# Layer 0's operands laid out on 128 partitions instead of 117, its loads cut at multiples of 16 rows

**Trace summary.** One profiled execution on the slowest core, in us unless ns is written; L12 is line 12 of the kernel. 1 busy time (PEld: TensorE's weight loads), 2 busy tenths in 40 slices (PEclk: granted clock), 3 DMA queues, 4 the chain that ended last, 5 costly groups with the idle time before them and its releaser, 6 DMA issues.

```text
span 1299.9 us, 13930 instructions
## 1 busy us (share of the span) xinstructions
PE 1229.8 (95%) x3892; PEld 727.0 (56%) x3892; DVE 1074.2 (83%) x630; ACT 625.3 (48%) x610; POOL 974.2 (75%) x484
## 2 busy tenths in 40 slices
PE   2769999999999999999999999999999999999999
PEld 1436555555556555556565555555555555655655
DVE  1659889888888988898889888888888888898882
ACT  1325445445545544455554445454544544554473
POOL 6278887787888887887888777798787778874440
PEclk9879999999999999999999999999999999999999
DMA  7946787666678766666787666678666667876610
GB/s 177 225 109 189 207 225 197 184 172 185 182 215 226 208 189 190 182 191 178 222 226 200 185 176 184 174 215 225 200 188 181 172 191 204 226 212 184 184 29 1
DMA packets 70222, 240.74 MB, mean 185 GB/s; under 512 B 16891, under 2 KB 33819, under 8 KB 50086
## 3 DMA queue, kind: packets, MB, share of 16 engines
q1 hardware_dynamic: 59974, 238.01, 65.3%
q0 software_dynamic: 10240, 2.64, 2.3%
HBM read 236.71 MB, written 3.87 MB: 185 GB/s over the span
## 4 chain that ended last, share of the span: by engine, by line
DMA 32%; issue 19%; PE 18%; DVE 12%; SPq 11%; POOL 5%; ACT 1%; DVEq 0%; ACTq 0%; POOLq 0%
DMA x_rot<-x_rows 17%; DMA x_spread<-x_rows 15%; DVE prod L485 11%; SPq L394 8%; PE ps L648 7%; POOL pool_lo L279 3%; POOL gathered L293 3%; PE ps L653 2%; PE ps L655 2%; PE ps L654 2%; DVE own_lo L493 2%; SPq L381 1%; SPq L377 1%; SPq L390 1%; PE ps L638 0%
## 5 line engine op out<-in xcount | busy, mean ns | idle before, releaser
L485 DVE TENSOR_TENSOR prod<-x_spread,ps 128x2048 f32<-128x2048 f32 (+1 forms) x352 | 719.5, 2089 | 102.3 <-DMA x_spread<-x_rows 66.3
L279 POOL TENSOR_TENSOR pool_lo<-prod,pool_hi 128x2048 fp32r<-128x2048 f32 x128 | 585.9, 4577 | 202.7 <-ACT pool_hi L749 202.1
L648 PE MATMUL ps<-prod,w_sb 128*128 128x512 f32 (+1 forms) x1408 | 640.1, 599 | 28.9 <-DVE prod L485 28.5
L648 PEld LDWEIGHTS ps<-prod,w_sb 128*128 128x128 f32 (+1 forms) x1408 | 265.0, 191 | 315.9 <-issue 262.8
L749 ACT ACTIVATE pool_hi<-prod 128x2048 fp32r<-128x2048 f32 x128 | 245.1, 1915 | 374.0 <-DVE prod L485 373.8
L293 POOL DMA_INDIRECT gathered<-table,rows_sb x320 | 338.6, 1058 | 84.9 <-issue 76.8
L653 PE MATMUL ps<-pool_lo,w_hi 128*128 128x512 f32 x512 | 235.3, 460 | 11.6 <-POOL pool_lo L279 11.6
L655 PE MATMUL ps<-pool_hi,w_hi 128*128 128x512 f32 x512 | 201.4, 393 | 0.0
L654 PE MATMUL ps<-pool_hi,w_lo 128*128 128x512 f32 x512 | 200.8, 392 | 0.0
L485 DVE TENSOR_TENSOR prod<-x_rot,ps 117x1536 f32<-117x1536 f32 x64 | 128.7, 2020 | 57.6 <-DMA x_rot<-x_rows 51.8
L749 ACT ACTIVATE own_hi<-prod 117x1536 fp32r<-117x1536 f32 x64 | 108.9, 1701 | 108.5 <-DVE prod L485 108.5
(11 more groups left out here) (57 smaller groups left out, 509.9 us busy)
## 6 DMA issues: line engine op xcount, KB each, us to landing
x_spread<-x_rows SPq DMA_DIRECT2D x288, 256.0 KB, 8.7
x_spread<-x_rows SPq DMA_DIRECT2D x128, 512.0 KB, 8.0
x_rot<-x_rows SPq DMA_DIRECT2D x32, 936.0 KB
x_rot<-x_rows SPq DMA_DIRECT2D x32, 702.0 KB
x_spread<-x_rows SPq DMA_DIRECT2D x32, 384.0 KB
x_spread<-x_rows SPq DMA_DIRECT2D x64, 192.0 KB
x_rep<-x_rows SPq DMA_DIRECT2D x32, 234.0 KB
gathered<-table,rows_sb POOLq DMA_INDIRECT x320, 2.9
```

The costliest lines, as they stand in the source:

```text
L279: nc.gpsimd.tensor_tensor(pool_lo[:, i, 0:end - first, :], prod[:, slot(t, unit), 0:end - first, :], pool_hi[:, i, 0:end - first, :].bitca ...
L485: last = nc.vector.tensor_tensor(prod[0:rows, slot(t, unit), c - first:c - first + m, :], left(rows, c, m), right(rows, c, m), ALU.mult)
L648: mm = nc.tensor.matmul(out_ps, w_native[rows, c - native_first, :], prod[rows, slot(t, unit), c - first, :], start=begin, stop=finish)
```

**Starting point.**

| | before |
|---|---|
| median of 3 runs | 1296.92 us |
| profiled execution, time | 1301.74 us |
| profiled execution, span | 1299.9 us |
| TensorE matmul busy | 1229.8 us (95%) |
| VectorE busy | 1074.2 us (83%) |
| GpSimd busy | 974.2 us (75%) |
| ScalarE busy | 625.3 us (48%) |
| mean granted TensorE clock | 0.989 |
| main DMA queue, share of 16 engines | 65.3%, 238.01 MB |

**Reference program.**

```
e = stack([tbl_f[ids[:, f]] for f in range(39)], axis=1)      # (1024, 39, 16)
x0 = xk = e
for idx, (W, b) in enumerate([(w0, b0), (w1, b1), (w2, b2)]):  # w0: (39, 39, 128), w1, w2: (39, 64, 128)
    z = relu(einsum('bhd,bkd,hks->bsd', x0, xk, W) + b[None, :, None])
    if idx != 2:
        xk = z[:, :64, :]; direct.append(z[:, 64:, :])
    else:
        direct.append(z)
z = sum(concatenate(direct, axis=1), axis=-1)                  # (1024, 256)
h = relu(concatenate([z, dense_ctx], axis=1) @ W_top1 + b_top1)
y = relu(h @ W_top2 + b_top2) @ W_top3
```

**Change tried.** The 39 fields are cut in two. The first 32 (`FRONT`) keep three groups of seven shifts each, on partitions 0 to 95. The last 7 go on partitions 96 to 127 (`BACK`): partition 96+j holds field 32+j (of the doubled rows), and all of these 32 partitions hold the same seven rows 32 to 38 as `x0_rot`, so that the pairs differ by which field the partition has. The weights are laid out to match, with zeros where no pair belongs. `x0_rep`, and each unit of `x0_rot`, is now loaded by two transfers (96 and 32 rows) in place of one of 117. Of the gathered rows 80 instead of 64 are written twice. VectorE, ScalarE and TensorE work on 128 partitions in layer 0 in place of 117; their instructions and columns stay as they were.

```diff
-C0_ROWS = [GP] * C0
+C0_ROWS = [P] * C0
+FRONT = FIELDS - C0
+BACK = slice(GROUPS * FRONT, P)
+BACK_ROWS = P - GROUPS * FRONT
+AGAIN = -(-(FRONT + BACK_ROWS - FIELDS) * SAMPLES // SLOTS)
...
             def write_x0(tile, half):
...
-                sp.dma_start(x0_rows(tile, 0, [[n, HALF], [FIELDS * TILE, 2], [1, n]]),
-                             gathered[0:HALF, half, :].unsqueeze(1).to_broadcast([HALF, 2, n])).then_inc(x0_written[half], 16)
-                sp.dma_start(x0_rows(tile, HALF * n, [[n, FULL - HALF], [1, n]]), gathered[HALF:FULL, half, :]
+                sp.dma_start(x0_rows(tile, 0, [[n, AGAIN], [FIELDS * TILE, 2], [1, n]]),
+                             gathered[0:AGAIN, half, :].unsqueeze(1).to_broadcast([AGAIN, 2, n])
+                             ).then_inc(x0_written[half], 16)
+                sp.dma_start(x0_rows(tile, AGAIN * n, [[n, FULL - AGAIN], [1, n]]), gathered[AGAIN:FULL, half, :]
                              ).then_inc(x0_written[half], 16)
...
             def load_rotations(t):
 
-                sp.dma_start(x0_rep[:, :], x0_rows(t, 0, [[TILE, FIELDS], [0, GROUPS], [1, TILE]])
+                sp.dma_start(x0_rep[0:BACK.start, :], x0_rows(t, 0, [[TILE, FRONT], [0, GROUPS], [1, TILE]])
+                             ).then_inc(rep_loaded, 16)
+                sp.dma_start(x0_rep[BACK, :], x0_rows(t, FRONT * TILE, [[TILE, BACK_ROWS], [1, TILE]])
                              ).then_inc(rep_loaded, 16)
                 for unit in ("0a", "0b"):
                     _, c, end = UNITS[unit]
-                    sp.dma_start(x0_rot[:, c:end, :],
-                                 x0_rows(t, c * TILE, [[TILE, FIELDS], [C0 * TILE, GROUPS], [1, (end - c) * TILE]])
+                    n = (end - c) * TILE
+                    sp.dma_start(x0_rot[0:BACK.start, c:end, :],
+                                 x0_rows(t, c * TILE, [[TILE, FRONT], [C0 * TILE, GROUPS], [1, n]])
+                                 ).then_inc(rot_loaded[unit], 16)
+                    sp.dma_start(x0_rot[BACK, c:end, :], x0_rows(t, (FRONT + c) * TILE, [[0, BACK_ROWS], [1, n]])
                                  ).then_inc(rot_loaded[unit], 16)
...
                 for unit in ("0a", "0b"):
-                    dve.wait_ge(rot_loaded[unit], 16 * (tile + 1))
+                    dve.wait_ge(rot_loaded[unit], 32 * (tile + 1))
...
             def copy_rep(tile):
-                act.wait_ge(rep_loaded, 16 * (tile + 1))
+                act.wait_ge(rep_loaded, 32 * (tile + 1))
```

More of the change, by code:

```diff
@@ L23 @@
 GROUPS = P // FIELDS
-GP = GROUPS * FIELDS
 SLOTS = -(-FIELDS * SAMPLES // P)
@@ L30 @@
 C0 = -(-ROTATIONS // GROUPS)
-C0_ROWS = [GP] * C0
+C0_ROWS = [P] * C0
[3 more added lines that the diff above has]
+AGAIN = -(-(FRONT + BACK_ROWS - FIELDS) * SAMPLES // SLOTS)
+assert BACK_ROWS >= C0 - 1 + ROTATIONS and C0 * GROUPS >= ROTATIONS
 C1 = -(-FIELDS // 2)
@@ L132, in tower @@
         gathered = sb("gathered", [P, 2, SLOTS * DIM])
-        x0_rep = sb("x0_rep", [GP, TILE])
+        x0_rep = sb("x0_rep", [P, TILE])
         prod = sb("prod", [P, RING, UNIT, TILE])
@@ L141, in tower @@
         direct2 = sb("direct2", [P, TILE])
-        w0_sb = sb("w0_sb", [GP, C0, SIZE])
+        w0_sb = sb("w0_sb", [P, C0, SIZE])
         w1_sb = sb("w1_sb", [P, C1 - 1 - SPLIT[1], SIZE])
         w2_sb = sb("w2_sb", [P, C1 - 1 - SPLIT[2], SIZE])
-        w0_hi = sb("w0_hi", [GP, SPLIT[0], SIZE], F32R)
-        w0_lo = sb("w0_lo", [GP, SPLIT[0], SIZE], F32R)
+        w0_hi = sb("w0_hi", [P, SPLIT[0], SIZE], F32R)
+        w0_lo = sb("w0_lo", [P, SPLIT[0], SIZE], F32R)
         w1_hi = sb("w1_hi", [P, SPLIT[1], SIZE], F32R)
@@ L169, in staged @@
                 "p (c s) -> p c s", s=SIZE)
-        w1_staged, w2_staged, w0b_staged = staged(0, P, SPLIT[1]), staged(1, P, SPLIT[2]), staged(2, GP, C0)
+        w1_staged, w2_staged, w0b_staged = staged(0, P, SPLIT[1]), staged(1, P, SPLIT[2]), staged(2, P, C0)
         ws_staged = staged(3, P, 2)
@@ L176, in tower @@
             x0_rot = passing.enter_context(
-                nc.sbuf_tensor("x0_rot", [GP, C0, TILE], F32))
+                nc.sbuf_tensor("x0_rot", [P, C0, TILE], F32))
             x0_spread = passing.enter_context(
@@ L207, in tower @@
         stacked_ps, stacked_ps_end = ps[HALF:P, 7, :], ps[HALF:P, 0, :]
-        rep_ps = ps[0:GP, 3, :]
+        rep_ps = ps[:, 3, :]
         x1 = ps[:, 4, :]
@@ L512, in layer0 @@
                 for unit in ("0a", "0b"):
-                    dve.wait_ge(rot_loaded[unit], 16 * (tile + 1))
+                    dve.wait_ge(rot_loaded[unit], 32 * (tile + 1))
                     products(t, unit, C0_ROWS, chunks_of(x0_rot), same(rep_ps))
-                low_parts(t, "0a", GP)
+                low_parts(t, "0a")
             def form(t, tile, unit, x, half=None):
@@ L819, in _ @@
             copy_rep(0)
-            high_parts(START, "0a", GP)
+            high_parts(START, "0a")
             factor1(START)
@@ L828, in turn @@
                 copy_rep(t + 1)
-                high_parts(t, "0a", GP)
+                high_parts(t, "0a")
                 outputs1(t, t)
@@ L914 @@
     offsets = starts[place // SAMPLES].reshape(P, SLOTS)
-    i = np.arange(FIELDS)
     w0 = a["L0_rec_w0"]
-    w0a = np.zeros((FIELDS, GROUPS, C0, SIZE), np.float32)
-    w0b = np.zeros((FIELDS, GROUPS, C0, SIZE), np.float32)
-    for r in range(ROTATIONS):
-        k = (i + r) % FIELDS
-        w0a[:, r // C0, r % C0] = w0[i, k]
-        if r:
-            w0b[:, r // C0, r % C0] = w0[k, i]
+    w0a = np.zeros((P, C0, SIZE), np.float32)
+    w0b = np.zeros((P, C0, SIZE), np.float32)
+    for i in range(FIELDS):
+        for r in range(ROTATIONS):
+            k = (i + r) % FIELDS
+            p, c = (GROUPS * i + r // C0, r % C0) if i < FRONT else (BACK.start + i - FRONT + r, i - FRONT)
+            w0a[p, c] = w0[i, k]
+            if r:
+                w0b[p, c] = w0[k, i]
     p = np.arange(P)
@@ L944 @@
         "ctx_t": a["dense_ctx"].T,
-        "w0a": w0a.reshape(GP, C0, SIZE), "w0b": w0b.reshape(GP, C0, SIZE),
+        "w0a": w0a, "w0b": w0b,
         "w1": paired(a["L0_rec_w1"].reshape(FIELDS, HALF, SIZE), "1"),
```

**Outcome.** Slower: a run takes 3.2% more time than it did.

The changed kernel takes 1339.25 us (median of 4 runs, 1334.48 to 1350.34) against 1298.96 us for the kernel before, now the median of 4 runs: a ratio of 1.032, 95% interval 1.027 to 1.037. It is slower by about 40 us, where 21 us of gain were forecast.

A forecast was written before the change was run, and what follows sets the result against it. TensorE was taken to bound the loop, idling for late x0_rot loads; 21.7 us of waits scaled to up to 25 us, taken as 20 us, plus about 1 us at the start: 1297 less 21 is 1276 us, range 1267 to 1291.

The forecast's parts named there:

- What bounds the loop: Whole loop: TensorE, busy without a gap through most of a 37.5 us turn, idling at one place per turn.
- The engines were unevenly loaded: x0_rot load: 117 rows shared unevenly over 16 engines; with 96 and 32 rows every engine gets the same.
- a tail of 0.3: End of the x0_rot load: about 2.6 us with only 0.29 to 0.30 of the DMA engines busy.
- levelling the tail: End of the x0_rot load: evening out the work brings the end forward by up to 1.8 us.
- the 21.7 us: TensorE's waits for product 0b in 22 turns: nearly all gone, scaled to 31 turns up to 25 us.
- The step that failed: x0_rot load: end up to 1.8 us earlier, against 0.65 us for more bytes; 0b lands some 1.1 us earlier.
- added bytes: x0_rot load: 128/117 of the bytes, 0.16 MB more at 249 GB/s, costing 0.65 us.
- 1.1 us earlier: 0b load of x0_rot: lands some 1.1 us earlier, covering most of TensorE's wait.
- The rival that the prediction named: Last x0_rot transfer: delayed more than balance gains, say 0.3 us a turn, 1306 us; slower by over 0.5%: chance 0.05.
- the added issues: SyncE's queue: three more issues, 0.9 us or less each, counted little; in the rival they delay the last x0_rot transfer.
- the repeated row: Rival's other cause, in the x0_rot load: stride-0 read of one row by 32 partitions delays the last transfer.

**Why the prediction was wrong.**

**What bounds the loop: right.** The prediction said that TensorE bounds the loop and idles at one place per turn, where VectorE waits for x0_rot. The changed kernel answers exactly there: TensorE's wait for that product went from 21.7 us to 55.2 us, and its other waits are under 1 us together.

**The engines were unevenly loaded: right in part.** The prediction took an uneven share of 117 rows over 16 engines from a DMA share of 0.84 and a tail of 0.3. For the share it holds: 13 x0_rot packets were in flight before, 16 after. The Trainium skill, page "DMA: Bandwidth & Descriptors", section "Why a DMA increments its semaphore by 16 and not by 1", says that a copy runs on the largest number of engines up to 16 that divides the slowest dimension of both its patterns. For 39 fields read into 117 partitions that is 13, and for the new ones 16; the 13 and 16 packets in flight agree. The tail was something else. Thirteen engines with nine rows each are even among themselves, and the tail stayed when all 16 had eight: in the last 2 us of the load 6.2 x0_rot packets were in flight on average before and 7.5 after. So levelling the tail, from which the prediction took up to 1.8 us, did not happen. What the change could give was nine rows per engine becoming eight. (A slip besides: the 21.7 us were read over 1100 us, some 29 turns of 37.5 us, so scaled to 31 turns they are 23 us and not 25.)

**The step that failed: a packet's duration was taken as fixed.** The sum brought the end forward by the tail's idle share, up to 1.8 us, against 0.65 us for added bytes, and priced these at the old load's 249 GB/s. In the changed kernel each engine's part of the two units of x0_rot (0a in packets of 6 KB, 0b in packets of 8 KB, mean durations) is 8 x 0.416 + 8 x 0.609 = 8.2 us. Before, it was 9 x 0.327 + 9 x 0.410 = 6.6 us, and with unchanged packets it would have been 5.9 us: 0.7 us gained and not 1.1. The load lands 1.7 us later after the start of the e load, in place of 1.1 us earlier.

**The main cause** of the 40 us is that the packets take longer, 0.609 us for 0.410 us in 0b, and what lengthens them is which partitions the 16 engines write together. The first is measured in the two traces; four more measurements speak for the second:

- The changed layout was also loaded as nine transfers, of 64, 32 and 32 rows. With the same source rows and bytes, sending the 64 rows to partitions 32 to 95 (and the next 32 to 0 to 31) takes 1312.2 us, and sending them to 0 to 63 (and the next to 64 to 95) takes 1345.6 us. In the first the 8 KB packets of the second half of the 64 rows take 0.40 us, in the second 0.63 us.
- Loading all 128 partitions with one transfer per operand, again 16 engines and the same bytes as the change, gives 0.325 us packets and 1273.6 us. So neither the bytes nor the 16 engines cost the time.
- Cutting these transfers in two at partition 64 brings the packets to 0.504 us and the time to 1293.3 us.
- With the 32 back partitions reading different rows in place of one repeated row the time stays at 1337.8 us, so the repeated source row is not it.

The Trainium skill, page "SBUF — State Buffer", section "Door 1: The DMA port swizzle", has a mechanism for this. The partitions are reached through 16 ports; 0 to 63 reach only eight of them, and 96 to 127 only eight. The Trainium skill, page "DMA: Bandwidth & Descriptors", section "The descriptor swizzle", says that a transfer of 128 partitions gives each engine a port of its own. Two engines on one port would take twice the 0.31 us of the shortest packets, 0.62 us, an estimate from that rule; the traces have 0.63 us on partitions 0 to 63, 0.315 us late in the 128-row transfer, and 0.609 us over the changed kernel's 0b load. With the 128-row transfer cut at partition 64 the same estimate fails: 0.504 us was measured. The trace names no port, so the mechanism itself is the page's; that the destination partitions alone can make packets this much longer is measured, for the pair of layouts above; that they account for the whole of the changed kernel's 0.609 us is argued from it.

By the same reading the old load was better than its shape looked. Its nine rows for each of 13 engines took 0.410 us a packet, so 13 engines spread over all the partitions beat 16 that crowd one half after the other; no run varied the old load by itself.

**The price.** In the two profiled executions (1299.9 and 1348.5 us; the second was the slowest of the changed kernel's runs) TensorE's waits for the product grew by 33.5 us, and its busy time by 18.0 us for the same 3892 matmuls; together 51.5 us against a span longer by 48.6 us. The second term is the clock. Two waits of the changed kernel in stretches (after the length, PE busy; the granted clock is third from the right):

```profile
629.00:631.00 2.00, 0.87 (x3) 0.20 (x2) 0.59 (x1) 1.12 (x3) 1.42 (x2) 1.00 0.22 41
631.00:633.00 2.00, 0.25 (x1) 0.25 (x2) 2.00 (x2) 0.92 (x2) 1.42 (x2) 1.00 0.05 6
633.00:635.00 2.00, 2.00 (x3) 0.72 (x3) 2.00 (x2) 0.00 (x0) 1.97 (x1) 0.55 0.06 4
635.00:637.00 2.00, 2.00 (x4) 0.86 (x3) 2.00 (x2) 0.00 (x0) 0.18 (x1) 0.60 0.03 4
...
670.00:672.00 2.00, 0.84 (x3) 0.18 (x1) 2.00 (x1) 1.10 (x2) 1.49 (x2) 1.00 0.07 7
672.00:674.00 2.00, 1.76 (x4) 0.87 (x5) 2.00 (x3) 0.89 (x2) 1.69 (x2) 1.00 0.06 5
```

After TensorE stood idle for most of 629 to 633 us, its clock was at the lower of its two levels (1.2 GHz in place of 2.4) for part of the next 4 us; after the shorter wait at 671 us it stayed high. From 100 us to the end of the loop the trace has 54.6 us at the lower level, before the change 6.8 us. The kernels of the experiments line up with this, roughly: with a wait for the product of 0.4, 23.7, 41.2, 47.4 and 50.8 us they were at the lower level for 0, 10.2, 34.1, 51.2 and 41.0 us. The prediction had no term for this: the longer waits were paid a second time, in slower matmuls.

**The rival that the prediction named** had the right sign, 1306 us, and blamed the added issues and the repeated row. The repeated row was without effect (1337.8 us). The issues of x0_rep and x0_rot took SyncE 3.9 us in the turn shown and 2.9 us before the change, and the last of them was over at 659.20 us, more than 10 us before the product could start. Three added transfers cost 20 to 25 us when the 128-row transfers are cut in two, but there the packets lengthen from 0.325 to 0.504 us, and the layout with 64 rows on partitions 32 to 95 has the most transfers, nine, and is 27 us faster than the changed kernel with six.

**Left open:** why the changed kernel is 46 us slower than the 128-row transfer cut in two, with six transfers each. They differ in where the rows are cut (96 and 32 against 64 and 64) and in which source rows they read, and neither was varied by itself. The 96-row transfer gives each engine six rows. By the rule of the Trainium skill's page "SBUF — State Buffer" (section named above), and if an engine takes successive rows, which no run here shows, some 11 engines share the eight ports of partitions 0 to 63 while some five have the other eight, and the 32-row transfer then crowds the ports of 96 to 127. The packets fit (0.55 to 0.57 us in the middle of the 0b load, 0.61 to 0.70 us at its end, mean 0.609 against 0.504 us), but that is no proof. Why the tail of about 2 us is there, before and after, was not looked into, and how much of a cut is due to the issue alone was not separated.

**What to carry to other kernels.**

Count the engines that a load uses, but also look at how long its packets take: here a higher DMA share at fewer GB/s (1.04 at 231 against 0.85 at 250) was the sign of packets that take longer. Rows in multiples of 16 are not enough; one transfer over all 128 partitions was the fast form here (in a kernel that multiplies the wrong pairs, so a layout that can use it is still to be found), 64 rows on 32 to 95 the next, and 64 rows on 0 to 63 or 32 rows by themselves the slow ones. Before splitting a load, price it with the packet durations of a load in the same kernel that already has the new shape. Here 8 packets at x0_spread's 0.46 us make 3.7 us for 0b, the same as the old 9 at 0.410 us: no gain. That was still too kind, as the layout with this very cut took 0.529 us a packet.

**What the hardware showed that was not expected.**

- An 8 KB packet took 0.325 us on average in a 128-row transfer, 0.410 us in the 117-row one on 13 engines, and 0.609 us in the 96 and 32 rows on 16 engines.
- The second half of the same 64 rows took 0.40 us a packet on partitions 32 to 95 and 0.63 us on 0 to 63. With the third group moved from 0 to 31 to 64 to 95, that was worth 33 us in the whole kernel.
- The untouched x0_spread loads (64 rows on 32 to 95, 32 rows on either side) had shown 0.46 us a packet all along, half as much again as the 0.31 us of the shortest, so a price for 32-row transfers stood in the trace of the kernel before.
